# Block scales and root refining moved among the next step's statistics, q ahead of d's low part, one value copied sooner

### What does this kernel compute?

```python
# x: (32, 512, 256) f32; reference of the whole layer, cut
xn = (x - mean) / sqrt(var + 1e-5)
h = layer_norm(xn) * gamma + beta                 # attention branch: a second norm
keys = h @ Wk.T + bk;  values = h @ Wv.T + bv
weight = exp((keys @ Wka.T + bka) / 16)
weight = weight / cumsum(weight, axis=1)
attn = cumsum(weight * keys, axis=1) * values
xq, xs = mx_quantize(xn)                          # blocks of 32, FP6 grid
ffn = (xq * xs) @ (wq * ws).T + bias
out = x + attn + ffn
```

### What does the change do?

VectorE: `block_scale` and the last three steps of `refine` leave the end of their step and stand between the four statistics operations at the start of the next; the first step of `refine` moves ahead of `block_max`, and the last one waits until the scales that read z_gain are made. GpSimd: `quantise` comes ahead of `d_low`. ScalarE: in steps with k % 4 = 2 the value copy comes ahead of the last normalise. In the step code, `back` and `off` say which earlier or later tile an operation belongs to.

```diff
--- before.py
+++ after.py
@@ -810,8 +810,11 @@
                     log_sum(1)
                     normalise(2)
                     share(1)
+                    if k % GROUP == 2:
+                        take_value()
                     normalise(3)
-                    take_value()
+                    if k % GROUP != 2:
+                        take_value()
                     guess()
                     z_high()
 
@@ -950,8 +953,8 @@
                 if k > 2:
                     weigh_keys()
                     z_low(1)
+                    quantise()
                     d_low(0)
-                    quantise()
                     dequantise()
                     attend()
 
@@ -1067,13 +1070,14 @@
                     dve.tensor_tensor(z_turned[:, k + 1, 1, :, f], (T, G[2])[f][:].rearrange("p (j t) -> p j t", j=J),
                                       z_turned[:, k + 1, 0, :, f], ALU.subtract).then_inc(zlo_first, 1)
 
-                def tile_stats(t=None):
+                def tile_stats(t=None, of=range(J)):
 
                     if t is None and not runs(n, AHEAD):
                         return
                     q, r = (t, t) if t is not None else (n + AHEAD, (k + AHEAD) % GROUP)
-                    wait(dve, x_in[r % UNROLL], 16 * (q // UNROLL) + 16)
-                    for j in range(J):
+                    if of[0] == 0:
+                        wait(dve, x_in[r % UNROLL], 16 * (q // UNROLL) + 16)
+                    for j in of:
                         dve.bn_stats(bn[:, r % GROUP, j, :], xs[:, q % X_RING, j]).then_inc(bn_done, 1)
 
                 def tile_mean_var(t=None):
@@ -1134,6 +1138,8 @@
                                                      ALU.mult, ALU.mult).then_inc(z_coef, 1)
                             ins = dve.scalar_tensor_tensor(z_root[:, lo:hi], half_rad[:, 1, lo:hi], -2.0, rs[:, 1, lo:hi], ALU.mult, ALU.mult)
                         if s == 4:
+                            if k > 2:
+                                wait(dve, q_coef, 2 * (n + 1) + 2)
                             ins = dve.tensor_tensor(z_gain[:, lo:hi], z_root[:, lo:hi], rs[:, 0, lo:hi], ALU.mult)
                         ins.then_inc(rs_step, 1)
 
@@ -1293,12 +1299,17 @@
                     tile_stats()
                     tile_mean_var()
                     block_max()
-                    block_scale(0)
-                    block_scale(1)
-                    block_scale(2)
                 if 2 < k < B:
-                    tile_stats()
+                    refine(2, 1)
+                    tile_stats(of=range(0, 1))
+                    block_scale(0, 1)
+                    refine(3, 1)
+                    tile_stats(of=range(1, 3))
+                    block_scale(1, 1)
+                    tile_stats(of=range(3, 4))
+                    block_scale(2, 1)
                     finish(0)
+                    refine(4, 1)
                     sum_weights(0)
                     pool_keys(0)
                     subtract_log(0)
@@ -1311,14 +1322,9 @@
                     attend()
                     halve()
                     pool_keys(1)
+                    refine(0)
                     block_max()
-                    block_scale(0)
-                    refine(0)
-                    block_scale(1)
                     refine(1)
-                    block_scale(2)
-                    for s in range(2, 5):
-                        refine(s)
                 if k >= B:
                     finish(0)
                     finish(1)
```

### Where does the old version spend its time?

The page is one execution under the profiler, slowest core; times in us unless marked ns, Lnnn a source line. Parts: engine busy times, 40 slices in busy tenths (PEclk is TensorE's granted clock), DMA queues, the critical chain, the costliest instruction groups (busy, mean ns, idle before and its releaser), DMA issues.

```text
span 424.8 us, 7806 instructions
## 1 busy us (share of the span) xinstructions
PE 394.7 (93%) x2285; PEld 232.4 (55%) x2285; DVE 384.2 (90%) x790; ACT 330.8 (78%) x532; POOL 382.0 (90%) x216
## 2 busy tenths in 40 slices
PE   3568789799999999999999999999999999999996
PEld 3334435355556665556555665665655566666664
DVE  2979899999999999999999999999999998888675
ACT  4649656988788888888788888888788888888650
POOL 1679597999999999999999999999999999999952
PEclk9757989999999999999999999999999999999999
DMA  7907249687787888777767788877775556668642
GB/s 221 288 23 149 51 99 218 140 169 189 178 169 181 198 197 192 152 162 184 176 167 178 176 194 198 187 156 173 176 173 128 129 131 135 150 148 150 148 100 99
DMA packets 167475, 68.27 MB, mean 161 GB/s; under 512 B 133280, under 2 KB 167456, under 8 KB 167456
## 3 DMA queue, kind: packets, MB, share of 16 engines
q1 hardware_dynamic: 167456, 68.04, 69.4%
HBM read 18.22 MB, written 16.78 MB: 82 GB/s over the span
## 4 chain that ended last, share of the span: by engine, by line
PE 73%; DVE 4%; POOL 2%; issue 1%; DVEq 0%; ACT 0%; POOLq 0%; ACTq 0%
PE product L456 13%; PE product L454 13%; PE product L455 13%; PE result_bank L493 6%; PE result_bank L472 6%; PE result_bank L474 6%; PE result_bank L473 6%; PE turned L456 3%; PE turned L454 3%; PE turned L455 3%; PE result_bank L466 3%; DVE sums L1146 1%; DVE pooled L1160 1%; POOL attn L916 1%; DVE xs L1175 1%
## 5 line engine op out<-in xcount | busy, mean ns | idle before, releaser
L454 PE MATMUL product<-z_turned,w_hi 128*128 128x512 f16 x320 | 123.5, 386 | 9.6 <-DVE w_lo L1033 4.7
L455 PE MATMUL product<-z_turned,w_hi 128*128 128x512 f16 x320 | 123.3, 385 | 0.0
L456 PE MATMUL product<-z_turned,w_lo 128*128 128x512 f16 x320 | 123.3, 385 | 0.0
L1146 DVE TENSOR_TENSOR_SCAN sums<-w,zero_bank 128x512 f32<-128x512 f32 x64 | 77.3, 1210 | 0.6 <-issue 0.6
L1160 DVE TENSOR_TENSOR_SCAN pooled<-keys,zero_bank 128x512 f32<-128x512 f32 x64 | 76.9, 1202 | 0.1
L908 POOL TENSOR_TENSOR keys<-keys,w 128x1024 f32<-128x1024 f32 x32 | 75.7, 2367 | 0.0
L641 ACT ACTIVATE w<-product,att_bias,att_scale 128x512 f32<-128x512 f32 x64 | 49.7, 776 | 27.8 <-PE product L456 25.7
L701 ACT ACTIVATE z<-xs,z_bias,rs 128x256 f32 (+1 forms) x124 | 69.4, 588 | 2.0 <-DVE z_bias L1133 2.0
L473 PE MATMUL result_bank<-w_hi,d_turned 128*128 128x256 f16 x256 | 69.8, 273 | 0.0
L474 PE MATMUL result_bank<-w_lo,d_turned 128*128 128x256 f16 x256 | 69.8, 273 | 0.0
L472 PE MATMUL result_bank<-w_hi,d_turned 128*128 128x256 f16 x256 | 69.8, 273 | 0.0
(11 more groups left out here) (115 smaller groups left out, 653.7 us busy)
## 6 DMA issues: line engine op xcount, KB each, us to landing
xs<-in_L_attn_hidden_states SPq DMA_DIRECT2D x32, 512.0 KB, 4.7
result<-xs SPq DMA_DIRECT2D x31, 512.0 KB, 5.0
d_turned<-d_parts SPq DMA_TRANSPOSE x32, 4.7
result<-xs SPq DMA_DIRECT2D x2, 256.0 KB, 2.2
z_turned<-z_parts SPq DMA_TRANSPOSE x31, 4.5
wka_nat<-in_L_attn_Wka SPq DMA_DIRECT2D x1, 256.0 KB, 3.0
w_nat<-in_L_attn_Wk SPq DMA_DIRECT2D x1, 256.0 KB, 5.6
w_nat<-in_L_ffn_weight SPq DMA_DIRECT2D x1, 256.0 KB, 7.0
```

The costliest lines, as they stand in the source:

```text
L454: pe.matmul(bank[:], w_hi[m][:, f, rows], turned[:, 0, :, f], start=(f == 0), stop=False)
L455: pe.matmul(bank[:], w_hi[m][:, f, rows], turned[:, 1, :, f], start=False, stop=False)
L456: last = pe.matmul(bank[:], w_lo[m][:, f, rows], turned[:, 0, :, f], start=False, stop=(f == H - 1))
L1146: dve.tensor_tensor_scan(sums[:, k % 2, h], w[:, k % 2, h], zeros, 0.0, ALU.add, ALU.add).then_inc(sum_done, 1)
```

### How fast was the old version?

| | |
|---|---|
| time, median of 3 runs | 425.43 us (425.33 to 426.52) |
| the profiled execution's own time, and its span | 426.67 us, 424.8 us |
| busy over the span | TensorE 93%, VectorE 90%, GpSimd 90%, ScalarE 78% |
| busy, 53 to 100 us | TensorE 40.54, VectorE 44.79, GpSimd 43.60, ScalarE 35.65 of 47.00 us |
| busy, 200 to 300 us | TensorE 99.83, VectorE 97.14, GpSimd 98.18, ScalarE 85.48 of 100.00 us |
| granted TensorE clock, 200 to 300 us | 1.00 |
| idle of GpSimd just ahead of xd (line 889) | 4.1 us over 32 instructions |

### What did the forecast say?

TensorE was taken to set the end, with three engines almost gapless. 0.25 us in 7 groups (1.75), less what VectorE gives back, with about 0.3 from the ramp, made near 1.8 us: 423.7 us, range 422.8 to 426.0.

### Did it help?

New time over old: 0.9965, so close to no change.

The changed kernel took 425.22 us, median of 12 runs, against 426.41 us for the kernel before in the same sessions. The ratio is 0.9965, 95% interval 0.9953 to 0.9977: 0.35% faster, about 1.5 us, while the two medians differ by 1.2 us. The profiled spans are 424.8 us before and 423.4 us after.

A forecast was written before the change was run, and what follows sets the result against it.

The forecast's parts named there:

- TensorE's loss: TensorE's transposes of attn: four steps take 47.06 us, 0.30 more than four free steps of 11.69 us.
- three engines run almost without gaps: From about 70 us on; over 200 to 300 us TensorE is busy 99.8%, GpSimd 98.2%, VectorE 97.1%.
- the waits ahead of the statistics: On VectorE: small operations put among the statistics hide waits of 3.2 us in 9 places, about 0.35 us each.
- VectorE had to come sooner: VectorE's pooled scan, ending at 213.56 us, also releases GpSimd's attn, so the sooner value copy alone frees almost nothing.
- The other step: ScalarE's sooner value copy takes away one releaser of GpSimd's attn by about 0.58 us, one normalise.
- GpSimd's part of the sum: q ahead of d's low part gives GpSimd slack, mainly useful in the ramp before 121 us: about 0.3 us.
- the number of groups: How often the four-step gain recurs: 0.25 us in 7 groups of four steps, 1.75 us.
- The rival: VectorE's first root refining waits 0.3 us for the guess in all 7 groups: 427.5 us; chance of slower 0.13.

### Why was the prediction right, and where its terms were off?

**The main cause.** VectorE's order of work was the limit of the four-step cycle. Before, it ran from 121 to 308 us without waiting for another engine, and four steps took 47.06 us where TensorE alone needs 46.78. Moving its small operations among the statistics gave it more room than that. With VectorE's moves alone, GpSimd's order and the place of the value copy as before, four steps took 46.78 us, and the kernel took 0.9974 (0.9954 to 0.9995) of the time before; the whole change took 0.9965 (0.9953 to 0.9977), 425.22 against 426.41 us.

**Where VectorE's time came from.** The turn of a plain step, one without root refining, from VectorE's timeline before (start us, us, line, operation):

```profile
213.47 1.20 DVE L1181 TENSOR_REDUCE zero_bank<-z 128x32 f32<-128x1024 f32 x1
214.71 0.20 DVE L1191 TENSOR_SCALAR zero_bank<-zero_bank 128x32 f32<-128x32 f32 x1
214.94 0.36 DVE L1196 RECIPROCAL q_mul<-zero_bank 128x32 f32<-128x32 f32 x1
215.22 0.13 DVE L1199 SCALAR_TENSOR_TENSOR q_back<-zero_bank,z_gain 128x32 f32<-128x32 f32 x1
215.30 1.41 DVE L1077 BATCH_NORM_STATS2 bn<-xs 128x6 f32 x4
216.62 0.73 DVE L1175 SCALAR_TENSOR_TENSOR xs<-result_bank,row_dn,xs 128x512 f32 x1
```

The same turn after:

```profile
212.71 1.23 DVE L1187 TENSOR_REDUCE zero_bank<-z 128x32 f32<-128x1024 f32 x1
213.84 0.42 DVE L1081 BATCH_NORM_STATS2 bn<-xs 128x6 f32 x1
214.18 0.18 DVE L1197 TENSOR_SCALAR zero_bank<-zero_bank 128x32 f32<-128x32 f32 x1
214.27 0.74 DVE L1081 BATCH_NORM_STATS2 bn<-xs 128x6 f32 x2
214.93 0.34 DVE L1202 RECIPROCAL q_mul<-zero_bank 128x32 f32<-128x32 f32 x1
215.18 0.37 DVE L1081 BATCH_NORM_STATS2 bn<-xs 128x6 f32 x1
215.47 0.17 DVE L1205 SCALAR_TENSOR_TENSOR q_back<-zero_bank,z_gain 128x32 f32<-128x32 f32 x1
215.55 0.74 DVE L1181 SCALAR_TENSOR_TENSOR xs<-result_bank,row_dn,xs 128x512 f32 x1
```

Before, the first scale started 0.04 us after the end of the maximum that it reads, and the reciprocal 0.03 us after the end of the scale. After, each operation stands behind one that it does not need, and starts 0.08 to 0.10 us ahead of that one's end. From the maximum's end to the start of `finish` this is 1.95 us before and 1.61 after: 0.34 us saved in this plain step.

The statistics' idle time in "issue" went as well. Over 121 to 308 us it was 2.7 us before and 0.7 after, 0.5 us less in four steps. In one plain step before, the statistics started at 226.91 us, 0.37 us behind an operation of 0.13 us; after, they stand right behind the block maximum of 1.2 us and started at 224.71 us, 0.09 us ahead of its end. That the longer operation hides the gap is a reading of these rows and was not tested by itself. The shorter turn and the shorter gap together save more in four steps than the 0.28 us that TensorE could use. With only the scales moved among the statistics four steps already took 46.78 us.

**Right: the size of TensorE's loss.** The prediction read 0.30 us per four steps from the starts of the transposes; all of it came back (0.28 us by the traces after). That three engines run almost without gaps from about 70 us on holds for TensorE only from 86 us: it stood idle 2.17 us ahead of 78.39 us and 1.23 us ahead of 85.54 us, and the change left this as it was (2.17 and 1.17 us).

**Right: the waits ahead of the statistics.** The prediction said that the move would hide them, 3.2 us in 9 places from 100 to 380 us. They fell to 0.8 us in 5 places.

**Right: VectorE had to come sooner.** The prediction said that the value copy alone frees almost nothing, because the pooled scan ends at almost the same moment: at 213.56 us, where the copy before, in ScalarE's row, ends at 213.59.

```profile
212.93 0.66 ACT L657 ACTIVATE val<-product,val_bias 128x512 f32<-128x512 f32 x1
```

With the copy alone GpSimd's attn waited for the scan instead of the copy, 0.59 us instead of 0.39, and four steps took 47.24 us. The other step, that the sooner copy takes away one of the two things that attn waits for, was of no use, however: with VectorE's moves alone the copy came early enough by itself, and the copy alone cost 0.18 us in four steps, because it delays the normalise that VectorE's block maximum waits for. The prediction had not seen that cost. In the changed kernel VectorE has room for it.

**Wrong: GpSimd's part of the sum.** The prediction gave about 0.3 us to the ramp before 121 us, where the slack that q ahead of d's low part gives GpSimd was to be of use. The slack came (idle ahead of xd fell from 4.1 to 0.4 us), but with that reordering alone the ramp, from the transposes at about 85 us to those at about 120 us, took 35.47 us against 35.48 before, and the ratio was 0.9999 (0.9981 to 1.0018). The whole change gained 0.38 us there, all in the last step, again a k = 2 step: by TensorE's timeline it took 12.07 us before (108.95 to 121.02), 12.06 with the reordering alone (108.22 to 120.28), 11.69 with VectorE's moves alone (108.39 to 120.08) and 11.69 in the whole change (109.10 to 120.79). So the size of this term came near by luck: it was one more loss of the four-step kind, and VectorE's moves took it away. The Trainium skill, page "Perfetto Trace Analysis", section "Identifying the Most-Contended Engine", ranks engines by occupancy; by that order GpSimd (98.18 of 100 us) would come ahead of VectorE (97.14). Here the measurement decides otherwise: idle of GpSimd that was freed turned into idle of GpSimd.

**Mis-sized: the number of groups.** The sum took 7 groups of four steps at 0.25 us. By TensorE's timeline, from the transposes at 121 us to those at 309 us (308 after), four groups of four steps, it took 188.25 us before and 187.12 after: 1.13 us, 0.28 in each of four groups. From there to the transposes at 403 us (401 after) it took 93.59 and 93.56 us: the last two groups lost nothing before. Statistics run six tiles ahead, the last of them start at 331.69 us, and from 356 to 392 us VectorE waits 1.58 us for TensorE in each step, so it has room there. Four losses of 0.28 us and the one of 0.38 ahead of 121 us make the 1.4 to 1.5 us that were measured, against 1.8 forecast. The forecast of 423.7 us itself came out 1.5 us low, mostly because it started from three runs with a median of 425.43 us, where the twelve have 426.41.

**The rival did not come true.** The prediction set against itself that the root's first refining, now ahead of the block maximum, would wait for ScalarE's guess and put 0.3 us on every four steps, for 427.5 us. The wait is real: 1.1 us in the four steps with root refining from 121 to 308 us, about 0.27 each. It is paid out of the room that the rest of the move makes. With the root refining alone, where little room is made, the stall is there too and four steps took 46.86 us, still less than 47.06. Beside the scales the root's move adds no room: over 121 to 308 us VectorE waited 5.7 us for TensorE with the scales moved alone, 5.0 with the root refining moved too.

### What carries over to other kernels?

When several engines are all over 97% busy, look for the one that waits for no other through a whole cycle. Here that one set the period, whatever name the last wait of another engine carried. On that engine, put an operation that needs the one just before it behind an independent one, and expect the gain to stop where the next engine becomes the limit. When a consumer waits for two releasers that end almost together, as here within 0.03 us, moving one of them alone gains next to nothing, and may cost where it pushes something that the limiting engine needs.

### What did the runs show of the hardware?

VectorE overlaps neighbours that do not need each other: `finish` started at 216.62 us, 0.09 us before the end of the statistics ahead of it (215.30 + 1.41). An operation that waits for the one just before it started 0.04 us after that one's end (214.71 against 213.47 + 1.20). By such pairs the dependence costs some 0.12 us, two thirds of the 0.18 us that a small operation (128x32) takes. One such wait was longer: 0.19 us ahead of the first operation that needs the statistics' aggregate. The Trainium skill, page "VectorE: DVE Perf Modes", section "The DRAIN you can't avoid", states that signalling after each operation costs nothing extra over signalling after the last. No run here leaves signals out, but the rows are in keeping with it: every one of these operations signals, and those that wait for nothing just made still overlap. What costs here is the wait for the operation just ahead.
